# A fused two-layer transformer kernel: the order of projections, logits, keys and gathers at the front of the second attention

## The chip, the cores and the metric

The kernel runs on one core of a Trainium2 chip. The time is that of one execution on the device, in microseconds (us), as the median of several runs. A core has five engines that run side by side and meet only at semaphores: TensorE (PE in the profile; its weight loads are PEld), VectorE (DVE), ScalarE (ACT), GpSimd (POOL) and SyncE (SP), which here only issues DMAs. TensorE writes to PSUM, eight banks of 128 partitions by 512 f32 words; VectorE and ScalarE read them, POOL does not.

## The reference

Two layers on x of 2 x 512 tokens by 256 channels, all float32. Each layer adds to x an attention and a feed-forward part of the layer-normalised x:

```python
x = x + L0_attn(norm(x)) + L0_ffn(norm(x))      # 16 heads of 128, causal; 16 latent experts, top 8
xn = norm(x)
x = x + L1_attn(xn) + L1_ffn(xn)                # 16 heads of 16, see below; 8 experts, top 2
```

The change lies in L1_attn and its neighbourhood:

```python
q, k, v = xn @ Wq.T, xn @ Wk.T, xn @ Wv.T
q, k = rope(q), rope(k)                         # rotation over all 256 channels
memory = einsum(elu(k) + 1, v); mem_out = (elu(q) + 1) @ memory / denominator
attn = softmax(q k^T / 4) @ v                   # per head of 16 channels, not causal
out = (g * mem_out + (1 - g) * attn) @ Wo.T     # g = sigmoid(gate) per head
router_logits = xn @ gate_w.T                   # of L1_ffn: top 2 of 8, softmax over them
```

## The kernel before

There are two batches of 512 tokens, so NT = 8 token tiles of 128, QT = 4 per batch. Products that need nearly full precision are done with operands split into a high and a low fp32r part, three matmuls for one. The order of all work is written out by hand for each engine, and semaphores join the engines.

**Projection.** `l1_tensor_project` (line 1064) runs on TensorE: `project(j)` for j = 0 to 3 makes queries and keys of batch j // 2, transposed, in two banks of 4 to 7; `project_values(j)` makes the values of token tiles 2j and 2j + 1 in bank j, 12 matmuls of 256 columns. Behind `project(3)` stand `project_values(2)` and `project_values(3)`. For each of eight chunks c (batch, query or key, channel half), VectorE multiplies by cosine and sine (two products in `l1_vector_project`, semaphore s_rope), POOL adds the two (`rotate`, s_rot), ScalarE rounds the high part (`high_part`, line 1126, s_hi1), and POOL or VectorE takes the low part (`rotated_lo`). Chunks 2 and 3 are the keys of batch 0, chunks 6 and 7 those of batch 1. ScalarE also copies the values out of PSUM (`copy_values`, line 1117, s_values), and makes elu(.) + 1 with POOL: `l1_lower(i)` (line 1152) is a chain of Relu, Exp, Relu on one chunk, `feature(i)` on POOL the sum.

**The loop of the attention.** Sixteen heads of two batches are PAIRS = 16 pairs of heads, each of 4 query tiles: TILES = 64. `l1_attend_tensor` (line 1305) goes through slots n two at a time. For slot n, a pair of heads has its operands in the ring `pairs`, which SP fills by six DMAs for a pair (`pair_load`, line 1268; it waits for high and low parts of the keys). Slot n makes two scores (`score`, line 1321), each 512 columns into a bank of a ring of three, banks 0 to 2; VectorE takes the maximum of each row (line 1450). The ring also serves the other products in the order of `turns()`. When the 16 maxima columns of two pairs (a quad q) are there, TensorE turns them (`turn_max`, line 1332), ScalarE copies them (line 1428), and SP gathers them as one more row of the pair's operand (`max_load`, line 1283, four DMAs). LAG_T = 13 slots behind, the score is made again, transposed and with its maximum taken off (`turned`, line 1308, L1317), ScalarE takes the exponential (line 1421), and `value_products` multiplies with the values (L1349).

**What stands between the scores.** At the end of a slot pair, TensorE does other pieces:

```python
if n in (0, 2):
    mix1_logits(pe, n // 2)
if n == 4:
    mix1_turn_logits(pe)
if n in (6, 8):
    l1_turn_keys(pe, (n - 6) // 2)
```

`mix1_logits` (line 1688) makes router logits of one batch in bank 5 or 6 (6 matmuls of 512 columns), ScalarE copies them out (line 1701), `mix1_turn_logits` (line 1707) transposes them into bank 7. `l1_turn_keys` (line 1041) transposes the key features of a batch (banks 5, 6 for batch 0 and 3, 4 for batch 1), ScalarE copies them (`l1_copy_keys`, line 1110), and the keyed product `l1_memory` (line 1052, L1059) at slots 10 and 12 multiplies them with the values; VectorE masks the result (`l1_mask_memory`, line 1179) at its slots 11 and 13. Slot 14 waits until VectorE has copied the router logits out of bank 7 (s_lg), which stands behind the second mask. Ahead of the first score, TensorE waits for all eight value copies.

**SP.** `l1_attend_loads` (line 1292) issues pairs 0 to 7, then the maxima of quad 0, three loads of the first weight chunk of the experts (`mix1_first_loads`, line 1624), the maxima of quad 1, and from then on two pairs and a quad in turn. POOL splits that chunk in `mix1_prepare` (line 1661).

Of the kernel before, what the change touches and what calls it, by code (L numbers as in the profile page):

```python
# [17 lines left out]
D = 256  # L18
# [3 lines left out]
NT = TOKENS // P  # L22
QT = SEQ // P
# [20 lines left out]
def program(nc, a):  # L44
    with ExitStack() as ctx:
# [995 lines left out]
        def l1_turn_keys(pe, b):  # L1041
            pe.wait_ge(s_feat, 2 * b + 2)
            if b == 0:
                pe.wait_ge(s_lgT, 2)
            for tt in range(QT):
                for m in range(KC):
                    mm = nc.tensor.transpose(keys_bank[b][tt // 2][:, ((tt % 2) * KC + m) * P:((tt % 2) * KC + m + 1) * P],
                                             L1a["k_feat"][:, KC * b + m, tt * P:(tt + 1) * P], ident[:, :])
                if tt % 2:
                    mm.then_inc(s_kT, 1)  # L1050

        def l1_memory(pe, b):
            pe.wait_ge(s_values, QT * (b + 1))
            pe.wait_ge(s_k_rows, 2 * b + 2)
            turn_free(pe, "keyed", b)
            for m in range(KC):
                st = KC * b + m
                for kt in range(QT):
                    mm = nc.tensor.matmul(turn_bank("keyed", b)[:, m * HM * C:(m + 1) * HM * C], L1a["k_rows"][:, QT * b + kt, m * P:(m + 1) * P],  # L1059
                                          L1a["values"][:, st, kt, :, :].rearrange("p h c -> p (h c)"),  # L1060
                                          start=(kt == 0), stop=(kt == QT - 1))
                mm.then_inc(s_mem_ps, 1)

        def l1_tensor_project(pe):
            def three(out, left, right, k0=True):
                terms = [(l, r) for l, r in ((left[0], right[0]), (left[0], right[1]), (left[1], right[0]))]
                k = 0
                for l, r in terms:
                    for c in range(KC):
                        mm = nc.tensor.matmul(out, l(c), r(c), start=(k == 0), stop=(k == 2 * KC + 1))  # L1070
                        k += 1
                return mm

            def project(j):

                b, w = j // 2, j % 2
                half = slice(b * SEQ, (b + 1) * SEQ)
                pe.wait_ge(s_xnl, 6 + 2 * b)
                if j < 2:
                    pe.wait_ge(s_l1_w, j + 1)  # L1080
                else:
                    pe.wait_ge(s_rope, 4 * (j - 1))
                for m in range(KC):
                    mm = three(bank[4 + 2 * (j % 2) + m][:, :],
                               [lambda c, v=v, m=m: v[:, w, c, m * P:(m + 1) * P] for v in (R1["w_hi"], R1["w_lo"])],
                               [lambda c, v=v: v[:, c, half] for v in (xnT_hi, xnT_lo)])
                mm.then_inc(s_proj1, 1)

            def project_values(j):

                pe.wait_ge(s_xnl, max(6, 5 + j))
                if j == 0:
                    pe.wait_ge(s_l1_w, 3)
                for t in (2 * j, 2 * j + 1):
                    mm = three(bank[j][:, (t % 2) * D:(t % 2 + 1) * D],
                               [lambda c, v=v: v[:, c, t * P:(t + 1) * P] for v in (xnT_hi, xnT_lo)],
                               [lambda c, v=v: v[:, 2, c, :] for v in (R1["w_hi"], R1["w_lo"])])
                mm.then_inc(s_v1, 1)

            project(0)  # L1100
            norm_tensor(pe, 1, 1)
            project(1)
            project_values(0)
            project(2)
            project_values(1)
            project(3)
            project_values(2)
            project_values(3)

        def l1_copy_keys(act, b):  # L1110
            for r in range(2):
# [5 lines left out]
        def l1_scalar_project(act):  # L1117
            def copy_values(j):
                act.wait_ge(s_v1, j + 1)
                for t in (2 * j, 2 * j + 1):  # L1120
                    b, kt = t // QT, t % QT
                    nc.scalar.activation(L1a["values"][:, KC * b:KC * (b + 1), kt, :, 0:DH1],  # L1122
                                         bank[j][:, (t % 2) * D:(t % 2 + 1) * D]
                                         .rearrange("p (m h d) -> p m h d", m=KC, h=HM), ACT.Identity).then_inc(s_values, 1)

            def high_part(c):
# [6 lines left out]
            high_part(1)  # L1133
            copy_values(0)
            high_part(2)
            copy_values(1)
            high_part(3)
            l1_lower(act, 0)
            high_part(4)
            l1_lower(act, 1)  # L1140
            high_part(5)
            copy_values(2)
            high_part(6)
            copy_values(3)
            high_part(7)
            l1_lower(act, 2)
            l1_lower(act, 3)

# [142 lines left out]

        def l1_attend_loads(sp):
            sp.wait_ge(s_ones, 1)
            for g in range(PAIR_RING):
                pair_load(sp, g)
            max_load(sp, 0)
            mix1_first_loads(sp)
            max_load(sp, 1)
            for q in range(2, QUADS):
                if 2 * q + 4 < PAIRS:  # L1300
                    pair_load(sp, 2 * q + 4)
                    pair_load(sp, 2 * q + 5)
                max_load(sp, q)

        def l1_attend_tensor(pe):
            pairs, values, z, row_max, pT = R1["pairs"], L1a["values"], L1b["z"], L1b["row_max"], L1p["pT"]

            def turned(t):
# [48 lines left out]
                    mm = nc.tensor.transpose(turn_bank("z", q)[:, i * P:(i + 1) * P], z[:, i * P:(i + 1) * P], ident[:, :])  # L1357
                mm.then_inc(s_zT1, 1)

            pe.wait_ge(s_values, NT)  # L1360
            for n in range(0, SLOTS, 2):
                t = n - LAG_T
                if n == LAG_T - 1:
# [19 lines left out]
                    gate_step(0, 0, 0, first=True)  # L1383
                if z_quad(n, Z_TURN) is not None:
                    turn_z(z_quad(n, Z_TURN))
                for kind, i in MIX_TURNS.get(n, []):
                    if kind == "keyed":
                        l1_memory(pe, i)
# [4 lines left out]
                    else:  # L1393
                        mix1_turn_weights(pe, i)
                if n in (0, 2):
                    mix1_logits(pe, n // 2)
                if n == 4:
                    mix1_turn_logits(pe)
                if n in (6, 8):
                    l1_turn_keys(pe, (n - 6) // 2)  # L1400

        def l1_attend_scalar(act):
            for n in range(SLOTS):
                if n == 0:
                    mix1_logits_turned_out(act)
                    nc.scalar.activation(L1a["gate"], L1a["gate"], ACT.Exp, scale=-1.0).then_inc(s_gates, 1)
                    l1_copy_keys(act, 0)
                    l1_lower(act, 4)
                    l1_lower(act, 5)
                    l1_copy_keys(act, 1)  # L1410
                if n == LAG_MAX + 1:
                    l1_lower(act, 6)
                    l1_lower(act, 7)
                if n == LAG_T:
# [508 lines left out]
        def _(pe):  # L1923
# [22 lines left out]
            attn_tensor_slot(pe, GROUPS, 3, tail=True, steps=(0,))  # L1946
            mix0_tensor(pe)
            norm_tensor(pe, 1, 0)
            l1_tensor_project(pe)
            l1_attend_tensor(pe)  # L1950
            mix1_tensor(pe)

        @block.scalar
# [152 lines left out]
```

## Time and profile before

| | us |
|---|---|
| median of 3 runs | 741.56 (739.66 to 742.14) |
| profiled execution, its own time | 743.16 |
| span of its profile | 741.2 |
| TensorE busy, matmuls | 688.7 (93%) |
| TensorE busy, weight loads | 528.7 (71%) |
| VectorE busy | 461.0 (62%) |
| ScalarE busy | 378.4 (51%) |
| GpSimd busy | 336.9 (45%) |

Times of instructions are counted from the start of the span. The layer-0 part ends near 457; the second normalisation and the projections of layer 1 reach to 487.8, the loop of the second attention from 490.8 to about 622, and the experts of layer 1 go to the end. A busy TensorE is not one at its peak: its clock has two levels, 1.2 and 2.4 GHz, and the granted clock (PEclk) says as a share of 2.4 GHz which one a stretch had.

### The profile page before, as it was taken

The numbers are of one execution on the slowest core, as the hardware profiler recorded it, in microseconds if no ns is written. First come the engines' busy times: TensorE is split into PE (matmuls) and PEld (weight loads), VectorE is DVE, ScalarE is ACT, GpSimd is POOL, SyncE is SP. The second block draws the span as 40 slices with busy tenths as digits, with TensorE's granted clock in tenths as the row PEclk, the third lists the DMA queues.
The fourth block names the chain that finished last, engine by engine and source line by source line (L and its number), as shares of the span: only waits on it lengthen the run. The fifth ranks groups of instructions, "written<-read, shape, count | busy, mean of one in ns | idle before, by whom it ended". The sixth has DMA issues, their size and how long they took to land.

```text
span 741.2 us, 12553 instructions
## 1 busy us (share of the span) xinstructions
PE 688.7 (93%) x3759; PEld 528.7 (71%) x3762; DVE 461.0 (62%) x1143; ACT 378.4 (51%) x778; POOL 336.9 (45%) x410
## 2 busy tenths in 40 slices
PE   3989999999999999999899998879899998999996
PEld 2778888988888898888877665656343334877775
DVE  6566667576666757676456786756689874233333
ACT  2466556465655646465254763275477675222221
POOL 4556483266625674254142446392100000477774
PEclk9999999999999999999899999896799999999999
DMA  6100010010100300000034650055043102033331
GB/s 224 44 15 30 30 58 1 1 43 17 57 0 3 106 1 0 1 0 1 0 107 154 217 196 3 1 95 97 11 76 64 25 23 81 21 100 100 100 101 60
DMA packets 24100, 41.99 MB, mean 57 GB/s; under 512 B 5976, under 2 KB 12888, under 8 KB 24048
## 3 DMA queue, kind: packets, MB, share of 16 engines
q1 hardware_dynamic: 24048, 41.41, 20.0%
q8 instruction: 19, 0.31, 0.2%
q14 instruction: 33, 0.27, 0.1%
HBM read 33.89 MB, written 1.15 MB: 47 GB/s over the span
## 4 chain that ended last, share of the span: by engine, by line
PE 63%; DVE 12%; issue 11%; ACT 7%; POOL 4%; DMA 1%; SPq 1%; POOLq 1%; ACTq 0%; DVEq 0%
PE bank L332 12%; PE bank L1349 4%; PE bank L1329 4%; PE bank L684 4%; PE bank L1722 3%; POOL rarena L1655 3%; PE bank L294 3%; DVE bank L406 3%; ACT rarena L384 3%; PE bank L263 3%; DVE farena L1450 3%; PE bank L1766 2%; PE bank L280 2%; PE bank L676 2%; PE bank L282 2%
## 5 line engine op out<-in xcount | busy, mean ns | idle before, releaser
L499 POOL TENSOR_TENSOR farena<-farena,small 128x128 f32<-128x128 f32 (+3 forms) x128 | 91.6, 722 | 172.8 <-DVE small L427 170.4
L361 ACT ACTIVATE farena<-bank,small 128x128 f32<-128x128 f32 (+3 forms) x128 | 67.6, 528 | 109.5 <-DVE small L406 108.7
L1450 DVE TENSOR_REDUCE farena<-bank 128x1 f32<-128x512 f32 x128 | 80.0, 684 | 23.6 <-PE bank L1329 23.6
L332 PE MATMUL bank<-xnT_hi,rarena 128*128 128x512 f32 x256 | 84.0, 411 | 1.5 <-DVE xnT_lo L125 1.4
L1421 ACT ACTIVATE farena<-bank 128x1024 f32<-128x1024 f32 x64 | 63.2, 1022 | 32.3 <-PE bank L1317 31.9
L354 ACT ACTIVATE rarena<-bank 128x512 fp32r<-128x512 f32 (+3 forms) x128 | 55.7, 435 | 39.6 <-PE bank L294 39.3
L413 DVE TENSOR_TENSOR rarena<-bank,rarena 128x512 fp32r<-128x512 f32 (+3 forms) x128 | 62.3, 487 | 5.0 <-ACT rarena L354 4.4
L406 DVE CUSTOM_DVE_ANT_0 bank<-bank,mask 128x128 f32<-128x128 f32 (+3 forms) x128 | 62.9, 492 | 2.7 <-PE bank L310 1.9
L438 DVE SCALAR_TENSOR_TENSOR rarena<-bank,small,rarena 128x512 fp32r<-128x512 f32 x64 | 47.7, 745 | 22.7 <-ACT rarena L384 22.7
L1329 PE MATMUL bank<-rarena 48*128 48x512 f32 x128 | 51.2, 497 | 7.2 <-ACT farena L1122 3.0
L1722 PE MATMUL bank<-xnT_hi,rarena 128*128 128x512 f32 x176 | 54.8, 403 | 3.0 <-DVE farena L1582 1.5
L1869 DVE TENSOR_TENSOR farena<-bank,farena 128x512 f32<-128x512 f32 x22 | 15.2, 692 | 66.8 <-PE bank L1722 66.8
L294 PE MATMUL bank<-ident,farena 128*128 128x128 f32 x320 | 56.5, 275 | 0.0
L1329 PEld LDWEIGHTS bank<-rarena 48*128 48x128 f32 x128 | 22.2, 204 | 45.7 <-DVE farena L1450 31.3
L308 PE MATMUL bank<-rarena 128*128 128x128 f32 (+3 forms) x128 | 50.2, 392 | 3.0 <-DVE rarena L438 2.8
L332 PEld LDWEIGHTS bank<-xnT_hi,rarena 128*128 128x128 f32 x256 | 46.8, 194 | 8.2 <-DVE xnT_lo L125 1.8
L263 PE MATMUL bank<-rarena 128*128 128x512 f32 (+3 forms) x128 | 43.5, 340 | 7.7 <-issue 5.7
L1560 POOL TENSOR_TENSOR farena<-farena 128x512 f32<-128x512 f32 x4 | 4.3, 1064 | 102.3 <-DVE farena L1552 102.3
L427 DVE RECIPROCAL small<-small 128x1 f32<-128x1 f32 x128 | 20.7, 162 | 47.2 <-ACT farena L361 47.2
L384 ACT ACTIVATE rarena<-bank,small 128x512 fp32r<-128x512 f32 x64 | 43.9, 685 | 8.7 <-PE bank L332 8.6
L294 PEld LDWEIGHTS bank<-ident,farena 128*128 128x128 f32 x320 | 41.4, 143 | 9.2 <-issue 0.6
L310 PE MATMUL bank<-rarena 128*128 128x128 f32 (+3 forms) x128 | 41.6, 325 | 0.0
(210 smaller groups left out, 1809.4 us busy)
## 6 DMA issues: line engine op xcount, KB each, us to landing
rarena<-routed SPq DMA_DIRECT2D x20, 512.0 KB, 4.1
rarena<-rarena SPq DMA_DIRECT2D x96, 64.0 KB, 2.3
farena<-in_m_chunk SPq DMA_DIRECT2D x33, 128.0 KB, 2.1
farena<-in_w_qk SPq DMA_DIRECT2D x16, 256.0 KB, 2.6
farena<-in_m_expert SPq DMA_DIRECT2D x16, 192.0 KB, 2.6
farena<-in_w_v SPq DMA_DIRECT2D x4, 512.0 KB, 3.3
farena<-in_w_o SPq DMA_DIRECT2D x4, 512.0 KB, 3.3
X<-in_x SPq DMA_DIRECT2D x2, 512.0 KB, 4.4
```

The source lines that it names most:

```text
L263: nc.tensor.matmul(out, v_hi[:, b, kt, hs], pT_hi[:, n, 0:w], start=(kt == 0), stop=False)
L294: mm = nc.tensor.transpose(pT_bank[i % 2][:, (q - i) * P:(q - i + 1) * P], prob[:, uu % 4, tri(q) + i * P:tri(q) + (i + 1) * P], ident[:, :])
L332: mm = nc.tensor.matmul(out, lhs, rhs, start=(m == 0), stop=(m == len(terms) - 1))
L361: nc.scalar.activation(prob[:, uu % 4, tri(i):tri(i) + w], score_bank[i % 2][:, 0:w], ACT.Exp, bias=neg_max[:, i:i + 1], scale=-1.0, accum ...
L384: nc.scalar.activation(out, proj_bank[n % 2][:, :], ACT.Identity, bias=bias).then_inc(s_proj_hi, 1)
L406: nc.vector.tensor_tensor_reduce(out=scores, in0=scores, in1=mask[:, SEQ - (i + 1) * P:SEQ], scale=-1.0, scalar=-ABSENT, op0=ALU.add, op1= ...
L413: nc.vector.tensor_tensor(pT_lo[:, i % 2, 0:w], pT_bank[i % 2][:, 0:w], f(pT_hi[:, i % 2, 0:w]), ALU.subtract).then_inc(s_pT_lo, 1)
L499: nc.gpsimd.tensor_tensor(p, p, row_inv[:, uu % 2, i:i + 1].broadcast_to((P, (i + 1) * P)), ALU.mult).then_inc(s_prob, 1)
L1329: nc.tensor.matmul(turn_bank("score", y)[:, :], pairs[rows, g % PAIR_RING, 0, i * P:(i + 1) * P], pairs[rows, g % PAIR_RING, 1, :], start= ...
L1421: nc.scalar.activation(L1p["pT"][:, t % PROB_RING, :, :], turned_bank[t % 2], ACT.Exp, scale=DH1 ** -0.5).then_inc(s_prob1, 1)
L1450: nc.vector.tensor_reduce(L1b["row_max"][:, q % 2, i, 2 * (n // QT % 2) + j:2 * (n // QT % 2) + j + 1], turn_bank("score", 2 * n + j), X_AXIS,
L1722: mm = nc.tensor.matmul(out, w[:, k, c * P:(c + 1) * P], v[:, c, half], start=(m == 0), stop=(m == 2 * KC + 1))
```

## The change

- Value projections 2 and 3 leave the place behind `project(3)` and go behind the four scores of slots 0 and 2. `values_bank` puts them in banks 3 and 4, since banks 0 to 2 are the ring's by then. Projection 3 of them waits for the rope products that read bank 4.
- The logits move from slots 0 and 2 to 4 and 6, the keys' turn of batch 0 from slot 6 to 8. At slot 10, ahead of keyed product 0, come the keys' turn of batch 1 and the turned logits, before at 8 and 4.
- Ahead of the first score TensorE waits for four value copies, not eight; the other four are waited for at keys' turn 1.
- ScalarE: `high_part(3)`, (4), (5), (6), (7) each come earlier against value copies and lower chains; value copies 2 and 3 go behind `high_part(7)`. Both key copies move from slot 0 to slot 10, behind the copy of the row maxima.
- SP: pairs 0 to 4, maxima 0, pairs 5 to 7, maxima 1, first weight chunk.

```diff
@@ l1_turn_keys @@
             if b == 0:
                 pe.wait_ge(s_lgT, 2)
+            else:
+                pe.wait_ge(s_values, NT)
@@ l1_tensor_project @@
+        values_bank = (bank[0], bank[1], bank[3], bank[4])
...
                 if j == 0:
                     pe.wait_ge(s_l1_w, 3)
+                if j == 3:
+                    pe.wait_ge(s_rope, 12)
                 for t in (2 * j, 2 * j + 1):
-                    mm = three(bank[j][:, (t % 2) * D:(t % 2 + 1) * D],
+                    mm = three(values_bank[j][:, (t % 2) * D:(t % 2 + 1) * D],
...
             project_values(1)
             project(3)
-            project_values(2)
-            project_values(3)
+            return project_values
@@ l1_scalar_project @@
             high_part(1)
             copy_values(0)
             high_part(2)
+            high_part(3)
             copy_values(1)
-            high_part(3)
+            high_part(4)
             l1_lower(act, 0)
-            high_part(4)
+            high_part(5)
             l1_lower(act, 1)
-            high_part(5)
+            high_part(6)
+            high_part(7)
             copy_values(2)
-            high_part(6)
             copy_values(3)
-            high_part(7)
             l1_lower(act, 2)
             l1_lower(act, 3)
@@ l1_attend_loads @@
-            for g in range(PAIR_RING):
+            for g in range(5):
                 pair_load(sp, g)
             max_load(sp, 0)
+            for g in range(5, PAIR_RING):
+                pair_load(sp, g)
+            max_load(sp, 1)
             mix1_first_loads(sp)
-            max_load(sp, 1)
@@ l1_attend_tensor @@
-            pe.wait_ge(s_values, NT)
+            pe.wait_ge(s_values, QT)
             for n in range(0, SLOTS, 2):
...
+                if n == 10:
+                    l1_turn_keys(pe, 1)
+                    mix1_turn_logits(pe)
                 for kind, i in MIX_TURNS.get(n, []):
...
                 if n in (0, 2):
-                    mix1_logits(pe, n // 2)
-                if n == 4:
-                    mix1_turn_logits(pe)
-                if n in (6, 8):
-                    l1_turn_keys(pe, (n - 6) // 2)
+                    project_values(2 + n // 2)
+                if n in (4, 6):
+                    mix1_logits(pe, (n - 4) // 2)
+                if n == 8:
+                    l1_turn_keys(pe, 0)
@@ l1_attend_scalar @@
                 if n == 0:
                     mix1_logits_turned_out(act)
                     nc.scalar.activation(L1a["gate"], L1a["gate"], ACT.Exp, scale=-1.0).then_inc(s_gates, 1)
-                    l1_copy_keys(act, 0)
                     l1_lower(act, 4)
                     l1_lower(act, 5)
+                if n == LAG_MAX + 1:
+                    l1_copy_keys(act, 0)
                     l1_copy_keys(act, 1)
-                if n == LAG_MAX + 1:
                     l1_lower(act, 6)
                     l1_lower(act, 7)
```

## Rows read from the trace of the kernel before

**Rows 1.** Busy time by stretch: stretch, us, engines (instructions), PEclk, DMA share, GB/s
```profile
484.80:522.40 37.60, 29.64 (x129) 20.52 (x127) 21.84 (x42) 21.58 (x41) 23.09 (x22) 0.77 0.52 90
...
502.80:516.40 13.60, 12.81 (x45) 9.31 (x45) 6.56 (x11) 9.53 (x17) 5.09 (x4) 0.50 0.52 86
...
523.60:533.80 10.20, 10.06 (x40) 3.94 (x40) 5.95 (x11) 4.90 (x6) 0.00 (x0) 0.52 0.01 1
```

**Rows 2.** The chain that ended last, 480 to 530: start us, us, what
```profile
482.21 0.66 ACT farena L1122 x2
...
486.90 0.53 ACT farena L1154
...
488.61 0.52 ACT rarena L1129
...
491.39 0.70 DVE farena L1450
...
492.64 2.86 PE bank L1696 x6
...
496.19 0.69 DVE farena L1450
...
497.42 1.60 PE bank L1696 x6
...
499.49 3.08 DVE farena L1450 x5
...
503.31 1.90 PE bank L1047 x8
...
505.98 0.69 DVE farena L1450
...
507.51 1.05 PE bank L1336 x4
...
512.56 3.94 PE bank L1059 x16
...
517.03 1.22 DVE farena L1450 x2
```

**Rows 3.** TensorE in order of time: start us, us, instructions, [idle before <-releaser]
```profile
484.76 0.64 PE L1070 MATMUL bank<-rarena,xnT_hi 128*128 128x256 f32 x4
...
490.79 0.73 PE L1329 MATMUL bank<-rarena 48*128 48x512 f32 x3 [3.00 <-ACT farena L1122]
...
500.66 0.66 PE L1710 MATMUL bank<-ident,farena 8*128 8x8 f32 x8
...
517.16 0.66 PE L1317 MATMUL bank<-rarena 49*128 49x512 f32 x2
...
530.98 1.91 PE L1349 MATMUL bank<-farena 128*17 128x512 f32 x8
...
534.82 1.05 PE L1349 MATMUL bank<-farena 128*17 128x512 f32 x8
...
537.50 1.05 PE L1349 MATMUL bank<-farena 128*17 128x512 f32 x8
```

**Rows 4.** SP's DMA issues in order of time: start us, us, instructions
```profile
481.62 31.16 SPq L1281 DMA_DIRECT2D rarena<-rarena  x48
...
512.83 3.17 SPq L1289 DMA_DIRECT2D rarena<-farena  x4
...
516.04 1.53 SPq L1621 DMA_DIRECT2D farena<-in_m_chunk  x3
...
534.17 7.76 SPq L1281 DMA_DIRECT2D rarena<-rarena  x12
...
543.47 2.70 SPq L1289 DMA_DIRECT2D rarena<-farena  x4
```

**Rows 5.** The page's DMA issues: KB each, us from issue to landing
```profile
rarena<-rarena SPq DMA_DIRECT2D x96, 64.0 KB, 2.3
```

**Rows 6.** POOL in order of time, the fifth and sixth rotation
```profile
485.33 2.56 POOL L998 TENSOR_TENSOR farena<-farena 128x512 f32<-128x512 f32 x2
```

More of the change, by code:

```diff
@@ L1122, in copy_values @@
                     nc.scalar.activation(L1a["values"][:, KC * b:KC * (b + 1), kt, :, 0:DH1],
-                                         bank[j][:, (t % 2) * D:(t % 2 + 1) * D]
+                                         values_bank[j][:, (t % 2) * D:(t % 2 + 1) * D]
                                          .rearrange("p (m h d) -> p m h d", m=KC, h=HM), ACT.Identity).then_inc(s_values, 1)
@@ L1303, in l1_attend_loads, with l1_attend_tensor @@
                 max_load(sp, q)
-        def l1_attend_tensor(pe):
+        def l1_attend_tensor(pe, project_values):
             pairs, values, z, row_max, pT = R1["pairs"], L1a["values"], L1b["z"], L1b["row_max"], L1p["pT"]
@@ L1948, in _ @@
             norm_tensor(pe, 1, 0)
-            l1_tensor_project(pe)
-            l1_attend_tensor(pe)
+            project_values = l1_tensor_project(pe)
+            l1_attend_tensor(pe, project_values)
             mix1_tensor(pe)
```

## The prediction

> **What bounds the kernel now.** I read the stages first, then the chain of work that ended last through the front of the second attention, then each engine in order of time, then the DMA queue. The front, from the last query and key projection to the loop slot in which gathered maxima and turned scores set in, takes 37.6 us at a mean granted clock of 0.77, with TensorE busy 29.6 us, VectorE 21.8, ScalarE 21.6: nothing is full, so waits and the clock set its length [rows 1]. The chain shows how they alternate: a VectorE maximum, a score, a piece of other TensorE work, and again [rows 2]. VectorE's two maxima per loop slot are the loop's rhythm; a piece of TensorE work behind four scores stops it once its three banks are drained. The last two value projections occupy TensorE from 484.76; then it waits 3.00 us, with ScalarE's copies of those values as releaser [rows 3]. Those copies stand behind two chains of Relu, Exp, Relu. So the first maximum starts at 491.39 [rows 2]. Then 25.64 us to the first maximum of slot 12 (517.03) pass for 24 maxima at 0.62 us (five in 3.08), or 15 us of VectorE; the rest is exposed pieces.
>
> **The start of the scores.** The wait for eight value copies becomes one for four. The first copies are over at 482.87 [rows 2]; ahead of the second one now comes one more 0.52 us copy (a high part), so still well under 485. What ends last is another wait. Pair 0 is six of the 48 DMAs that SP issues in 31.16 us, 0.649 each [rows 4]: the sixth goes at 481.62 + 5 x 0.649 = 484.87, and lands 2.3 us later [rows 5], at 487.17. A first score and its maximum are 0.60 us apart (490.79 to 491.39) [rows 2, 3]: 487.77. VectorE also waits for the seventh rotation on POOL, the second of the two that end at 485.33 + 2.56 = 487.89 [rows 6]. First maximum: 487.95, 3.44 us earlier. Each microsecond by which the pair lands later than 487.3 comes off this gain.
>
> **Slots 0 to 6.** The moved pieces: values 2 and 3 take the places of the logits (after slots 0 and 2), the logits those of the turned logits and first keys (4 and 6). Values are 12 matmuls of 256 columns, logits 6 of 512, the same columns, so I price one by the other. Before, logits 0 at the low clock took 2.86 us and that slot pair 491.39 to 496.19 = 4.80; logits 1 at the high clock took 1.60 and its slot pair 3.30 [rows 2].
>
> Slot 0: TensorE will have been idle from 484.76 to 487.17, 2.4 us against 3.00 before, after which logits 0 ran at the low clock. Bounds: 3.3 if the clock stays, 4.8 if it falls again. I take 4.8, the nearest case. Slots 2, 4, 6: 3.3 each, because logits 1, the one piece that comes behind four scores and another such projection, ran at the high level.
>
> The Trainium skill, page "TensorE: Matmul & The Clock Gate", section "What's actually happening", calls the low clock the default that activity releases. Here logits 1 behind logits 0 agree with it; by that rule slot 0, which comes behind a shorter pause and full projections, could cost 3.3, and the sum would be 1.5 lower. The sum goes by the rows.
>
> Together 14.7, so slot 8 starts at 487.95 + 14.7 = 502.65, where before it did at 505.98 [rows 2]: still 3.33 ahead, though two pieces more have been done.
>
> **Slots 8 to 12.** Before, 505.98 to 517.03 = 11.05 us held maxima turn, keys 1, keyed product 0 [rows 2]. Now it holds maxima turn and keys 0, then keys 1, the turned logits and keyed product 0. Added: one more turn of keys, 1.90 [rows 2], and the turned logits, 0.66, which before lay hidden behind maxima [rows 3]. Both are behind slot 10's scores, where VectorE has nothing left: fully exposed, +2.56. Removed: score 22's wait for the row maxima, some 0.4 (507.51 + 1.05 + 1.90 = 510.46, and the keyed product starts at 512.56: 2.1 us for four scores of 512 columns, 1.7 us at 1.2 GHz); and if the clock is still high at slot 8, half of maxima turn 1.05 and keys 1.90, -1.5. In the trace the low clock set in after two slot pairs without a projection, and the 13.6 us from 502.8 to 516.4 ran at 0.50 [rows 1]. Now projections reach to the end of slot 6, so I take the saving: 11.05 + 2.56 - 0.4 - 1.5 = 11.7. Bounds: 11.7 and 13.2. Maximum of slot 12: 514.35, against 517.03, or -2.7.
>
> **What else must not come later.**
> *ScalarE.* Its row-maxima copy stands behind the logits' copies and two Relu-Exp-Relu chains: logits 1 end at 499.25 + 1.2 + 1.6 = 502.1, two copies and the gate 0.8, two chains of 488.61 - 486.90 = 1.71 each [rows 2], so maxima rows at 506.3 to 506.8. Score 22 wants them about then, no stall. Key copies 0 follow, at 508, before the keyed product at 510. No table load is added: the 1.71 us from a chain's first Relu to the copy behind it are three activations and nothing else [rows 2].
> *SP.* Five pairs, then maxima 0. The queue is free at 481.62 + 30 x 0.649 = 501.1, so the gather of maxima goes at 506.8; before, its first issue (512.83) to the first turned score (517.16) took 4.33 [rows 3, 4]: 511.2, with turned scores due near 514.5. That is 3.3 us of cover. Three pairs now sit behind four maxima DMAs (3.17 us [rows 4]): pair 5 is whole by 506.8 + 3.17 + 3.9 + 1.7 = 515.6, and slot 20 scores come near 531 (534.82 before [rows 3]); pairs 6 and 7 follow every 3.9 us, and a pair lasts four slots, 5.4 us or more. The three weight-chunk loads, 1.53 us, move behind maxima 1 and ahead of pair 8: before, pairs 8 and 9 were issued by 534.17 + 7.76 = 541.93 and SP then waited until 543.47 for the next maxima [rows 4], 1.54 us of cover, just enough. POOL's splits of those chunks come some 15 us later, near 533, and POOL has no work from 523.6 to 533.8 [rows 1].
> *New waits.* Value projection 3 waits for a rope product that is over before the rotations at 485.33 [rows 6]. Keys 1 wait for all value copies, which follow projection 3 (about 495.5) by under 1 us. Behind both on TensorE stand only scores; neither stalls.
> After slot 12 the instructions are those of before, in step with VectorE, TensorE and ScalarE, not with any fixed time, so -2.7 should reach the end. Profiled execution 743.16 - 2.7 = 740.5; its difference to the median shown, 741.56, is 1.6, so the median becomes 741.56 - 2.7 = **738.9**.
>
> **The rivals.**
> *Forecast, 0.46:* -1.5 to -4.0, so 737.6 to 740.1.
> *The clock holds, 0.18.* If it stays up over the shorter pause: slot 0 3.3, -1.5 more. The pause before slot 14 was followed by 10.2 us at 0.52 [rows 1]; a slot pair there took 534.82 - 530.98 = 3.84, later 2.68 [rows 3], so three slot pairs spared give 3.5 more. 741.56 - 4.2 = 737.4, or 733.9 with both. For it: projections spread among scores. Against: both pauses remain, the one ahead of slot 0 at 2.4 us. The skill's rule above is this rival's.
> *The clock falls before slot 8's turns, 0.18.* Without the 1.5 saved: -1.2, 740.4, no change to be measured. Transposes and 48-row scores did not hold it at 502.8.
> *The SP order bites, 0.04.* The chunk loads eat their 1.54 us cover and more, every later gather is late by up to 1.5: 741.56 - 2.7 + 1.5 = 740.4.
> *Slower, 0.14: the clock stays low through the front.* Two more projections now break the scores; if the spread pieces do not lift the clock, slots 2, 4 and 6 cost 4.8 and not 3.3, +4.5, and slot 8 saves nothing, +1.5: -2.7 + 6.0 = +3.3, 744.9. It decides from two such pieces: with two low (+3.0) nothing is gained, with all and the turns it is slower. For it: 0.50 for 13.6 us with TensorE 12.8 busy, busy alone is no cover. Against: logits 1 ran at 1.60 us behind only one dense piece.
>
> **How the numbers follow.** 0.3%, or 2.2 us, is about what a measurement of this kernel can tell from no change; faster means under 739.3. Of the forecast's 0.46 some 0.34 lies there, with the holding clock 0.18 and 0.03 of the rest: 0.55. Slower: 0.14. Same: 0.31. The range runs from 735.0 (the holding clock but its last part) to 742.5 (half of what leads to the slower case); it leaves out about 0.05 below and 0.13 above.
>
> **What would show it.** In the changed profile: TensorE idle about 2.4 us ahead of the first score, ended by a pair's DMA; first maximum near 488; slot pairs of some 4.8, 3.3, 3.3, 3.3; no turned score waiting for a gather; first turned score near 514.5; SP idle for 5 us after pair 4. Wrong it would be if a value copy or the row-maxima copy on ScalarE released TensorE late, if projections of 2.8 us show up in slots 2 to 6, or if turned scores wait for DMAs from slot 28 on.

## The result, and the profile after

The changed kernel takes 733.73 us, median of 4 runs (730.54 to 735.12), against 741.85 us of the kernel before run beside it (739.66 to 745.75): ratio 0.989, interval 0.986 to 0.993. Forecast was 738.9, and the time lies under the range of 735.0 to 742.5. Faster was right; the gain is 8.1 us and not 2.7. The profiled execution took 733.25 us with a span of 731.2, 10.0 less than the span of before.

The page of the changed kernel, its busy times and the granted clock by fortieths of the span:

```profile
PE 680.4 (93%) x3762; PEld 525.0 (72%) x3762; DVE 462.2 (63%) x1143; ACT 377.8 (52%) x778; POOL 336.9 (46%) x410
...
PEclk9999999999999999999899999799999999999998
```

TensorE is 8.3 us less busy with nearly the same instructions, and VectorE's busy time hardly moved (461.0 to 462.2): what left is in the main matmul time at the low clock, as the stretches below show. Next, the chain that ended last through the front (start us, us, what):

```profile
484.44 2.34 DMA rarena<-rarena
...
487.49 0.70 DVE farena L1460
...
488.74 2.67 PE bank L1074 x12
...
492.18 0.69 DVE farena L1460
...
493.41 1.62 PE bank L1074 x12
...
495.50 0.69 DVE farena L1460
...
498.81 0.69 DVE farena L1460
...
500.04 1.60 PE bank L1706 x6
...
505.75 0.48 ACT farena L1438
...
506.79 1.02 PE bank L1049 x8
...
508.39 2.06 PE bank L1061 x16
...
510.99 1.23 DVE farena L1460 x2
...
512.35 2.11 PE bank L1061 x16
```

Read against [rows 2]: the front starts with the landing of pair 0's sixth DMA (2.34 us) and the first maximum is at 487.49. Slot 0's value projection takes 2.67 us, slot 2's 1.62 and the logits 1.60. The turn of keys takes 1.02 where it took 1.90, keyed product 0 2.06 where it took 3.94. Slot 12's first maximum is at 510.99. The stretches (us, busy of the engines, PEclk before the last two) say why:

```profile
483.90:516.20 32.30, 23.94 (x130) 16.34 (x128) 21.83 (x42) 22.60 (x42) 19.76 (x16) 0.95 0.47 76
488.90:492.30 3.40, 3.40 (x15) 2.71 (x14) 1.21 (x3) 2.27 (x5) 3.17 (x3) 0.50 0.63 106
492.30:519.80 27.50, 22.01 (x125) 14.32 (x127) 19.61 (x39) 18.25 (x32) 11.68 (x10) 1.00 0.44 71
519.80:523.00 3.20, 3.20 (x16) 1.22 (x8) 2.09 (x4) 0.92 (x1) 0.00 (x0) 0.50 0.39 66
523.00:560.00 37.00, 35.70 (x225) 14.71 (x228) 32.41 (x54) 27.87 (x33) 5.01 (x7) 1.00 0.44 76
```

From 492.3 to 519.8 TensorE had 2.4 GHz throughout; before, 13.6 us of the like stretch ran at 1.2 GHz [rows 1]. The low stretch behind the pause ahead of slot 14 is there again, but 3.2 us long and not 10.2. TensorE and SP in order of time (start us, us, what):

```profile
486.92 0.70 PE L1336 MATMUL bank<-rarena 48*128 48x512 f32 x3 [2.60 <-DMA rarena<-rarena]
...
504.94 0.50 PE L1336 MATMUL bank<-rarena 48*128 48x512 f32 x2
506.28 0.50 PE L1336 MATMUL bank<-rarena 48*128 48x512 f32 x2 [0.84 <-ACT farena L1438]
506.72 1.09 PE L1049 MATMUL bank<-ident,farena 128*128 128x128 f32 x8
...
511.29 0.50 PE L1324 MATMUL bank<-rarena 49*128 49x512 f32 x2
...
516.14 0.50 PE L1324 MATMUL bank<-rarena 49*128 49x512 f32 x2 [1.70 <-DVE farena L1847]
...
519.28 1.61 PE L1356 MATMUL bank<-farena 128*17 128x512 f32 x8
...
523.67 1.05 PE L1356 MATMUL bank<-farena 128*17 128x512 f32 x8
...
526.36 1.05 PE L1356 MATMUL bank<-farena 128*17 128x512 f32 x8
...
540.21 0.72 PE L1324 MATMUL bank<-rarena 49*128 49x512 f32 x3 [0.57 <-DMA rarena<-farena]
```

```profile
481.05 19.53 SPq L1286 DMA_DIRECT2D rarena<-rarena  x30
506.26 2.48 SPq L1294 DMA_DIRECT2D rarena<-farena  x4
508.83 11.84 SPq L1286 DMA_DIRECT2D rarena<-rarena  x18
523.73 2.47 SPq L1294 DMA_DIRECT2D rarena<-farena  x4
526.25 1.54 SPq L1631 DMA_DIRECT2D farena<-in_m_chunk  x3
```

TensorE waits 2.60 us for pair 0 and 1.70 ahead of slot 14. SP issues 30 DMAs, is idle until 506.26, and the gather of maxima is there just when turned score 0 wants it: by the trace's landing times the last of its four DMAs is down at 511.25, and turned score 0 starts at 511.29, 0.25 us behind the score ahead of it. In the same kernel run again the landing is at 512.31 and the turned score at 512.63, 0.01 us behind its score. So there is next to no cover. At 540.21 a turned score waits 0.57 us for a gather, the first one behind the chunk loads.

To compare kernels whose earlier parts differ by chance (the first projection of layer 1 starts at 468.09 before, at 467.16 after), the table counts from that projection to the first maximum of each slot, worked out from VectorE's rows, in one profiled execution each. The ratio is that to the kernel before run beside it, whose median was 739.4 to 741.9:

| kernel | slot 0 | slot 8 | slot 12 | slot 14 | slot 22 | median us | ratio (interval) |
|---|---|---|---|---|---|---|---|
| before | 23.3 | 37.9 | 48.9 | 55.0 | 69.4 | 739.4 to 741.9 | 1 |
| changed | 20.3 | 34.9 | 43.8 | 49.8 | 61.9 | 733.73 | 0.989 (0.986 to 0.993) |
| changed again | 20.1 | 34.9 | 43.7 | 49.7 | 61.9 | 733.68 | 0.991 (0.989 to 0.994) |
| e1 early wait | 20.6 | 32.4 | 43.2 | 57.5 | 73.4 | 742.97 | 1.004 (1.001 to 1.006) |
| e2 paired | 20.0 | 35.7 | 49.2 | 55.2 | 68.0 | 739.79 | 0.998 (0.996 to 1.000) |
| e3 dense before | 23.3 | 39.4 | 49.2 | 56.1 | 70.0 | 740.54 | 0.999 (0.997 to 1.002) |
| e4 old SP | 20.1 | 34.8 | 43.7 | 57.2 | 73.1 | 742.92 | 1.002 (1.000 to 1.004) |
| e5 dense pauses | 20.4 | 33.7 | 42.5 | 48.5 | 59.6 | 729.69 | 0.986 (0.982 to 0.990) |
| e6 logits out first | 20.4 | 34.9 | 43.8 | 48.2 | 59.2 | 730.77 | 0.988 (0.985 to 0.992) |
| e7 chunks first | 19.8 | 34.5 | 45.0 | 51.0 | 65.4 | 733.04 | 0.988 (0.983 to 0.993) |
| e8 pauses gone | 20.1 | 33.4 | 42.2 | 46.6 | 59.0 | 730.08 | 0.986 (0.981 to 0.990) |
| e9 start and SP | 20.3 | 32.3 | 42.7 | 48.7 | 59.8 | 730.99 | 0.987 (0.984 to 0.991) |
| e10 SP alone | 23.4 | 37.9 | 48.9 | 54.9 | 69.3 | 741.27 | 1.002 (0.999 to 1.004) |
| e11 e9 tidied | 21.1 | 34.3 | 44.6 | 49.0 | 61.2 | 731.98 | 0.989 (0.985 to 0.993) |
| e12 logits later | 20.6 | 35.4 | 46.3 | 50.7 | 62.4 | 733.24 | 0.990 (0.988 to 0.992) |
| e13 values back | 20.6 | 35.7 | 44.5 | 50.5 | 64.2 | 737.69 | 0.997 (0.995 to 0.999) |
| e15 old ScalarE | 20.1 | 34.8 | 43.6 | 49.6 | 63.4 | 732.65 | 0.991 (0.987 to 0.994) |

Of the 7.5 us by which slot 22 comes earlier, 3.0 are the start, none is in slots 0 to 8, 2.1 are slots 8 to 12, 0.2 slots 12 to 14, and 2.2 slots 14 to 22. Further on the profiled execution of before waits 0.90 us for a gather at 584.4, with 3.4 us of low clock behind it, and 1.28 us at 608.9; the changed kernel's waits 0.57 us at 540.2 and 0.66 at 576.2. These are single executions, so the 10.0 us between their spans need not equal the medians' 8.1. Nor is each profiled execution near its kernel's median: e13's took 733.86 us (the fastest of ten, median 737.69), e6's 728.46 (median 730.77), e7's 736.17 (median 733.04).

### The profile page after: what moved, and what is told of

Same layout as the page of the kernel before. It is cut to its first block, busy times and chain, and to the rows that moved or that the text cites. A ratio compares the mean times of both kernels' runs of the same rounds, so it can differ in the third digit from the quotient of the medians.

```text
span 731.2 us, 12558 instructions
## 1 busy us (share of the span) xinstructions
PE 680.4 (93%) x3762; PEld 525.0 (72%) x3762; DVE 462.2 (63%) x1143; ACT 377.8 (52%) x778; POOL 336.9 (46%) x410
## 3 DMA queue, kind: packets, MB, share of 16 engines
q1 hardware_dynamic: 24048, 41.41, 20.4%
## 4 chain that ended last, share of the span: by engine, by line
PE 54%; issue 14%; DVE 12%; POOL 9%; ACT 7%; SPq 3%; DMA 2%; POOLq 1%; DVEq 0%; ACTq 0%
PE bank L332 9%; PE bank L684 4%; PE bank L1732 3%; PE bank L1356 3%; POOL rarena L1665 3%; DVE bank L406 3%; ACT rarena L384 3%; PE bank L1776 3%; PE bank L1336 2%; DVE farena L1460 2%; PE bank L294 2%; PE bank L263 2%; PE bank L676 2%; PE bank L677 2%; PE bank L280 2%
## 5 line engine op out<-in xcount | busy, mean ns | idle before, releaser
L1732 PE MATMUL bank<-xnT_hi,rarena 128*128 128x512 f32 x176 | 54.9, 403 | 3.0 <-DVE farena L1592 1.5
L1336 PE MATMUL bank<-rarena 48*128 48x512 f32 x128 | 47.2, 460 | 7.7 <-DVE farena L1460 3.0
L1336 PEld LDWEIGHTS bank<-rarena 48*128 48x128 f32 x128 | 20.4, 189 | 42.7 <-DVE farena L1460 30.0
L384 ACT ACTIVATE rarena<-bank,small 128x512 fp32r<-128x512 f32 x64 | 43.8, 685 | 8.6 <-PE bank L332 8.6
L1665 POOL TENSOR_TENSOR rarena<-farena,scale 128x256 fp32r<-128x256 f32 x33 | 24.8, 750 | 37.8 <-PE bank L1776 22.5
```

The source lines that it names most:

```text
L384: nc.scalar.activation(out, proj_bank[n % 2][:, :], ACT.Identity, bias=bias).then_inc(s_proj_hi, 1)
L1336: nc.tensor.matmul(turn_bank("score", y)[:, :], pairs[rows, g % PAIR_RING, 0, i * P:(i + 1) * P], pairs[rows, g % PAIR_RING, 1, :], start= ...
L1732: mm = nc.tensor.matmul(out, w[:, k, c * P:(c + 1) * P], v[:, c, half], start=(m == 0), stop=(m == 2 * KC + 1))
```

## The experiments

**e1, the early start alone.** The kernel before with these edits (and values 2 and 3 in banks 3 and 4, with their waits):

```diff
-            pe.wait_ge(s_values, NT)
+            pe.wait_ge(s_values, QT)
```

> The kernel before with the early start alone: values 2 and 3 stay behind the last projection but write banks 3 and 4, the scores wait for four value copies, keys 1 for all eight. Logits, keys, ScalarE and SP keep their order. Clock theory (the start gives some 3 us, the rest comes from projections spread over slots 0 to 6, which hold the high clock until slot 12): first maximum at 488.5, 3 us earlier; slots 4 and 6 hold no projection, so the low clock sets in near slot 6 or 8 and keyed product 0 takes near 3.9 us; time 738 to 739.5, some 0.4% under before. Rival, that the early start carries all: about the time of the changed kernel, 733 to 735.

Neither: 742.97 us, slower than before. The first maximum did come 2.7 us earlier and slot 12 5.7 us. Then TensorE stood (its rows in e1, start us, us, what, idle before):

```profile
510.49 0.49 PE L1335 MATMUL bank<-rarena 48*128 48x512 f32 x1 [0.17 <-DVE farena L1189]
516.60 0.80 PE L1323 MATMUL bank<-rarena 49*128 49x512 f32 x2 [5.62 <-DMA rarena<-farena]
...
517.75 3.99 PE L1061 MATMUL bank<-farena 128*128 128x136 f32 x16
523.45 0.80 PE L1323 MATMUL bank<-rarena 49*128 49x512 f32 x2 [1.70 <-DVE farena L1843]
```

Turned score 0 waits 5.62 us for the gather of maxima, which SP issues only behind 48 DMAs for pairs. In the kernel before both came to the same moment (the gather's last DMA landed at 517.11, and the score ahead of turned score 0 started at 517.08), so neither showed as a wait. And the wait costs more than itself: keyed product 1 runs at the low clock in 3.99 us, the low level lasts until 540, and slot 22 is 11.4 us behind the changed kernel's. Low clock there had been before, too: from 499.2 to 509.5, as later in e9.

**e4, the changed kernel with SP's old order.**

```diff
-            for g in range(5):
+            for g in range(PAIR_RING):
                 pair_load(sp, g)
             max_load(sp, 0)
-            for g in range(5, PAIR_RING):
-                pair_load(sp, g)
-            max_load(sp, 1)
             mix1_first_loads(sp)
+            max_load(sp, 1)
```

> The changed kernel with SP's order of before: eight pairs ahead of the maxima of quad 0. If the order of SP matters: the 48 issues end near 512.2, the gather lands near 516.5, and the first turned score, at 511.3 in the changed kernel, waits 4 to 5 us: 737.5 to 739. If it doesn't (gathers hidden anyway): within 1 us of the changed kernel, 733 to 735. The wait would also be a pause of TensorE and could bring the low clock behind it, 2 us more.

742.92 us, more than the 2 us extra allowed for. The wait is there, and the stretch behind it (TensorE's wait, then busy times with the granted clock):

```profile
515.64 0.80 PE L1322 MATMUL bank<-rarena 49*128 49x512 f32 x2 [4.80 <-DMA rarena<-farena]
...
516.79 3.99 PE L1061 MATMUL bank<-farena 128*128 128x136 f32 x16
```

```profile
516.00:538.00 22.00, 20.30 (x77) 10.10 (x77) 10.94 (x23) 8.68 (x9) 3.93 (x6) 0.50 0.10 24
538.00:560.00 22.00, 21.61 (x135) 9.20 (x133) 19.57 (x34) 16.28 (x19) 1.06 (x1) 0.98 0.40 66
```

A wait of 4.80 us, then 22 us at 0.50 with TensorE 20.3 busy. Up to slot 12 this kernel equals the changed one within 0.1 us; from there to slot 22 it loses 11.2. This wait and the clock behind it account for the 9.2 us between the medians; the only later wait for a gather up to 640 is 0.75 us at 586.3, and the changed kernel has two of that size.

**e10, SP's order alone**, the same edit the other way on the kernel before.

> The kernel before with SP's new order alone. In it the first turned score was not waiting for its gather (row maxima copied at 511.4, SP free at 512.8), so an earlier gather finds nothing to release: within 0.3% of before, 739.5 to 742. If the gather did end there: 1 to 2 us faster.

As expected: 741.27 us, ratio 1.002. In its profile the gather is down at 515.26, 2 us before the turned score at 517.35 wants it. Start and gather order are each worth nothing or less alone.

**e9, e1 with SP's new order.** Values 2 and 3 stay behind the last key projection; logits, keys and ScalarE as before.

> The early start of e1 together with SP's new order (five pairs, maxima 0, three pairs, maxima 1, chunks), values 2 and 3 still behind the last projection, logits, keys and ScalarE's order as before. Theory of three conditions (early start, early gather, projections spread): the first turned score no longer waits some 5 us as in e1, slot 14 starts near 52 us after the first projection instead of 57.5; but slots 4 and 6 hold no projection and keyed product 0 runs at the low clock, so it stays 2 to 4 us over the changed kernel: 736 to 738.5. Rival, that start and gather order carry all and the spread nothing: 733 to 735.

730.99 us: under both, and 2.7 us under the changed kernel. My theory of three conditions was wrong in the third; these two edits give all the gain and more. (The changed kernel, run beside it on the same chip, took 732.26 us or more, e9 731.85 or less.) Stretches of e9:

```profile
484.60:499.00 14.40, 12.48 (x67) 8.35 (x66) 11.70 (x20) 10.86 (x23) 14.29 (x12) 1.00 0.62 102
499.00:508.50 9.50, 8.71 (x32) 6.07 (x31) 5.62 (x10) 8.93 (x17) 3.62 (x3) 0.51 0.23 38
508.50:560.00 51.50, 47.60 (x294) 21.60 (x294) 42.62 (x78) 33.37 (x38) 6.49 (x9) 0.99 0.46 78
```

Values 2 and 3 and the logits follow each other nearly without a pause, so slots 0 to 4 run at 2.4 GHz. The low clock does set in behind slot 6, at 499.2, as I had argued, but it meets transposes and most of keyed product 0, not projections, and slot 12 is reached at 42.7 all the same. No low stretch follows the pause ahead of slot 14.

**e13, only the values' move undone** in the changed kernel:

```diff
             project(3)
+            project_values(2)
+            project_values(3)
             return project_values
...
-                if n in (0, 2):
-                    project_values(2 + n // 2)
```

> The changed kernel with value projections 2 and 3 back behind the last key projection, in banks 3 and 4; all the rest of the change kept, so slots 0 and 2 hold nothing but scores. Theory A (moving the values into the slots is a cost, paid back by nothing): they run in the 2.6 us in which TensorE waits for pair 0, TensorE does not pause and slot 0 stays at the high clock, slots 0 and 2 last 2.5 us each and not 4.7 and 3.3; slot 8 starts near 31.8 us after the first projection and not 34.9: 730 to 731.5. Theory B (projections in slots 0 to 6 are needed to hold the clock to slot 12): slots 0 and 2 without one let it fall before slot 6, logits, keys and keyed products at the low level, 733 to 737.

Nearer to theory B, and a little above its 733 to 737: 737.69 us, 4.0 over the changed kernel. TensorE in e13, then its stretches:

```profile
488.52 2.89 PE L1338 MATMUL bank<-rarena 48*128 48x512 f32 x5 [0.62 <-DVE farena L1460]
491.60 2.49 PE L1338 MATMUL bank<-rarena 48*128 48x512 f32 x4 [0.19 <-DVE farena L1460]
494.02 2.08 PE L1706 MATMUL bank<-xnT_hi,rarena 128*128 128x512 f32 x4
...
499.18 2.07 PE L1706 MATMUL bank<-xnT_hi,rarena 128*128 128x512 f32 x4
```

```profile
483.00:492.00 9.00, 7.78 (x40) 5.19 (x38) 7.10 (x13) 8.70 (x18) 8.71 (x8) 1.00 0.62 102
492.00:502.00 10.00, 9.52 (x20) 5.18 (x19) 5.52 (x10) 3.54 (x7) 6.76 (x6) 0.52 0.62 100
```

Slots 0 and 2 do last 2.4 us each, 3.2 us saved. But behind them the clock is at 0.52, the logits take some 2.9 us each, and slots 4 and 6 cost 5.15 us each instead of 3.3. Theory B is borne out only there: from 502.7 the clock is high again, keyed product 0 takes 2.12 us, and slots 8 to 12 last 8.8 us as in the changed kernel. The profiled execution, the fastest of ten, does not show all of the 4.0 us; at slot 22 it is 2.3 us behind. As I read it, with the logits at slots 4 and 6 the values are needed at 0 and 2 to carry the clock to them; with the logits at 0 and 2 (e9) they are not.

**e2, the same pieces in two slots**, the logits of the changed kernel moved up behind the values of slots 0 and 2:

```diff
                 if n in (0, 2):
                     project_values(2 + n // 2)
-                if n in (4, 6):
-                    mix1_logits(pe, (n - 4) // 2)
+                    mix1_logits(pe, n // 2)
```

> The changed kernel with both logits moved up behind the value projections of slots 0 and 2, so that slots 4 and 6 hold no projection; the same work, nothing else moved. Clock theory: the low clock sets in between slots 4 and 8, keys 1.9 us and keyed product 0 3.9 us as in the kernel before, slot 12's first maximum some 3 to 5 us later than in the changed kernel: 737 to 739. Rival, that the order and the early start pay whatever the clock: two long gaps in place of four short ones, 1 to 1.5 us more than the changed kernel, 734.5 to 735.5, with keys near 1.0 and keyed product 0 near 2.1 us.

739.79 us, at and above the clock theory's bound: 6.1 us lost by moving two pieces four slots. Slot 8 is 0.8 us later, slots 8 to 12 take 13.5 us and not 8.8, with the low clock from 503.9 to 517.4, behind the bare scores of slots 4 and 6 (stretches of e2):

```profile
503.00:517.00 14.00, 13.35 (x50) 9.79 (x50) 6.83 (x12) 9.66 (x19) 4.47 (x4) 0.53 0.22 37
...
524.00:531.00 7.00, 6.98 (x28) 2.81 (x24) 4.94 (x8) 3.87 (x4) 0.00 (x0) 0.53 0.02 3
```

**e3, the kernel before with added matmuls**, six of 512 columns in each of slots 4 and 6, whose results nobody reads:

```diff
+                if n in (4, 6):
+                    dense(bank[4][:, :], 6)
```

> The kernel before with six additional matmuls of 512 columns in each of slots 4 and 6, results unused. Clock theory: they cost some 0.8 us of exposed time in slot 4 and 1.5 in slot 6, but hold the high clock, so that maxima turn, keys and keyed product 0 run in half the time (11.05 us from slot 8 to slot 12 become near 7.7): 2 us net gain or more, 737.5 to 740, faster though it does more work. Rival (early start and order pay): only the added work counts, 743 to 745.

Between the two: 740.54 us, no change, with twelve matmuls more. In the profile the low clock sets in at 513.9 and not at 502.7: the maxima turn and the turns of keys run at the high clock, and slots 8 to 10 take 3.4 us and not 5.0. But then score 22 waits for ScalarE's copy of the row maxima, in that order of ScalarE behind key copies and two chains, and the clock falls behind the wait, so that keyed product 0 still takes 3.72 us:

```profile
513.59 0.52 PE L1329 MATMUL bank<-rarena 48*128 48x512 f32 x2 [1.74 <-ACT farena L1434]
```

So dense work did hold the clock longer, but that it pays in time is not shown by this run.

**e5 and e6, the two pauses of the changed kernel.** e5 adds matmuls in both; e6 takes the second away by VectorE's order:

```diff
+            dense(bank[2][:, :], 10)                # ahead of the first score
...
+                    dense(bank[5][:, :], PAUSE)     # 6, ahead of slot 14
```

```diff
-                    l1_mask_memory(dve, 1)
                     mix_gates(dve)
                     mix1_fill(dve)
                     mix1_logits_out(dve)
+                    l1_mask_memory(dve, 1)
```

> The changed kernel with ten additional matmuls of 512 columns, results unused, in TensorE's 2.6 us pause ahead of the first score and six in its 1.7 us pause ahead of slot 14. Clock theory: slot 0's projection runs in 1.5 us and not 2.7, slots 14 to 18 have no low stretch (3 us of it in the changed kernel): 1.2 + 1 to 2 less, 730 to 732. Rival, that pauses do not set the clock: no change or 0.5 us slower, 733.5 to 735.

> The changed kernel with VectorE's gates, fill and copy of the router logits ahead of the mask of keyed product 1, which slot 14 otherwise waits out. If that wait is on the path: slot 14 starts at the end of keyed product 1, 1.6 us earlier, and the pause that was followed by a low stretch is gone, 1 to 2 us more: 730 to 732. If something else (the exponential of the first turned score, a gather) ends there anyway: under 0.5 us, 733 to 734.5.

e5: 729.69 us, e6: 730.77. The theory that the pauses set the clock holds in both, in e5 by a little more than expected. In e5 slot 0's projection runs at the high level and its slot pair takes 3.3 us; no low stretch is left from 483 to 545. In e6 slot 14 starts right behind keyed product 1, 1.6 us earlier, and slots 14 to 22 take 11.1 us and not 12.2. Useless matmuls make the kernel 4 us faster than the changed one.

**e8, e7, e11, e12, e15.** e8 joins the ten matmuls, e6's order and the chunk loads ahead of maxima 1; e7 moves only the chunk loads; e11 is e9 with e6's order and e7's; e12 is e11 with the logits at slots 2 and 4; e15 is the changed kernel with ScalarE's projection part in the order of before.

> The changed kernel with the ten dense matmuls ahead of the first score, the router logits copied out ahead of mask 1, and the chunk loads ahead of maxima 1. If pauses and the clock are what is left in this front: slot 0 near 3.3 us, slot 14 1.6 us earlier, no low stretch, no gather waited for at slot 28: 726.5 to 728.5, the fastest of all. If these overlap: 729 to 730, as e5 or e6 alone.

> The changed kernel with the three chunk loads ahead of maxima 1 instead of behind. Forecast's rival on SP's order: the loads delay pairs 8 and 9 and maxima 2 by 1.5 us, of which the trace of the changed kernel shows a wait of 0.57 us of TensorE near slot 28. If they do: 0.5 us less, 733.2. If the wait has another cause: the same time and the same wait.

> e9 (early start and SP order alone) with the router logits copied out ahead of the mask of keyed product 1, and the chunk loads ahead of maxima 1. Slot 14 some 1.6 us earlier as in e6, 0.5 us less at the gathers of slot 28: 728.5 to 729.5. If the clock takes it back (fewer idle times, no low stretch to spare here): 730 to 731.

> e11 with the logits at slots 2 and 4 and the turned logits at 6. If projections spread towards slot 8 hold the clock for keys and keyed product 0 (low for 9 us in e9): slots 8 to 12 take 8.8 and not 10.4 us, 726.5 to 728. If the order of the pieces is worth nothing beyond their sum: the time of e11, or 0.5 us more, since the turned logits lose their cover.

> The changed kernel with ScalarE's projection part in the order of before (high parts 3 to 7 behind value copies and chains); key copies stay at slot 10. The first scores wait for a pair's DMA, not for ScalarE; value copies 2 now hold up high parts 6 and 7 until 491.3, which only later pairs need (pair 8 at slot 32): within 1.5 us of the changed kernel, 733 to 735. If the order is what let the scores start: first maximum 1 us or more later, and 735 or more.

e8 took 730.08, as e5: slot 14 comes 1.9 us earlier than in e5, but two gathers are waited for (1.16 us at 526.0 and 0.79 at 575.1) and the clock falls behind the first, that of maxima 1, ahead of which the chunk loads now stand. e11 waits for the same gather, 1.01 us.

e7: 733.04, within the spread of the changed kernel; the effect of 0.5 us can't be read. Its profiled execution, of 736.17 us, shows something else. Up to 521, where SP issues the chunk loads, it is the same program as the changed kernel, and yet the low clock set in at 509.1, for 3.4 us in the middle of slots 10 to 12, and again from 519.3 to 529.5, behind the same pause of 1.70 us:

```profile
508.78 3.76 PE L1061 MATMUL bank<-farena 128*128 128x136 f32 x16
...
521.66 1.91 PE L1356 MATMUL bank<-farena 128*17 128x512 f32 x8
...
526.85 1.91 PE L1356 MATMUL bank<-farena 128*17 128x512 f32 x8
```

Keyed product 0 took 3.76 us and not 2.06, and slots 14 to 22 lasted 14.4 us, as in the kernel before, and not 12.2. So the order of the work does not settle by itself where the clock falls; the same instructions can meet it or not.

e11 (731.98) and e12 (733.24) missed what was expected of them and gave nothing over e9. In e11 the 1.6 us of slot 14 are lost again in a wider low stretch ahead of it, 497.5 to 511.1. e12 was to show that logits nearer to slot 8 hold the clock for the keys; with nothing but scores in slot 0 it fell already at 493.7, was high again from 500.6 to 504.0, and keyed product 0 took 3.88 us. e15: 732.65, so ScalarE's order carries nothing that can be measured.

**The changed kernel again.**

> The changed kernel once more, with the kernels it is compared with on the same chip. If its gain lies in where the projections stand and not in how the clock happened to fall in four runs: 732 to 735, high clock from slot 2 to slot 12 again. If luck played a part: nearer 738, and the low clock sets in before slot 12 in this profile.

733.68 us, ratio 0.991, and the same profile to 0.2 us up to slot 22. Of the ten executions nine took 732.26 to 738.05 us and one 747.41. So the gain is not an accident of four runs.

## Why the prediction was wrong, point by point

*The start.* Right. Forecast 3.44 us earlier, ended by a pair's DMA after 2.4 us; measured 3.0 counted from the first projection, after 2.60. (The rotations of [rows 6] are the sixth and seventh, as the prediction takes them, and not the fifth and sixth.)

*Slots 0 to 6.* Right: 14.7 forecast, 14.6 measured, as one slot pair of 4.7 and three of 3.3. The clock fell in slot 0 as before.

*Slots 8 to 12, the step that failed.* Forecast 11.7, bounds 11.7 and 13.2; measured 8.8. I had halved the maxima turn and one turn of keys only, and left the other turn of keys (1.90) and keyed product 0 (3.94) at the low level. At the high level they are 0.9 and 1.9 less: 11.7 - 2.8 = 8.9, the measured term. That the sum closes so well is in part luck: I had struck out score 22's wait and kept the four scores around it at the low level, 1.7 us; they took 1.8 (504.94 to 506.72), with the scores at the high level and 0.84 us of wait. So the lower bound did not hold the case in which all of the stretch is at 2.4 GHz: I let the clock hold to slot 8 by one argument and did not ask what the same argument gives for slot 12. That the spread pieces are worth time is shown by e2 against the changed kernel, 6.1 us of median; that they do not hold the clock in every execution is shown by e7's profile.

*"After slot 12 the instructions are those of before ... so -2.7 should reach the end."* Failed by a further 2.2 us in the two profiles. The low stretch behind the pause ahead of slot 14 was 3.2 us long, before 10.2. I had this in the rival that the clock holds, with 3.5 us for it and 0.18 chance; that rival's lower time, 733.9, is 0.2 from the measured one, but by luck: the clock did not stay up in slot 0, and in place of that 1.5 us came the 2.8 us of slots 8 to 12. Why the same pause was followed by 10.2, 3.2 and, in e9, no low clock is not settled, nor is it shown that the change is the cause, since it was followed by 6.8 us in e15 and by 10.2 in e7; without the pause (e6) or with it filled (e5) there was none.

*SP's order.* The gather landed as forecast, at 511.25 against 511.2, but the cover of 3.3 us was not there, because the front became 3 us faster than forecast and wanted it at 511.29 and not near 514.5. Its worth was not priced at all. I looked at what the new order could delay, not at what the old one would have cost once the front is 3 us shorter. The kernel before had two chains of one length, TensorE's and SP's, and e1 shows the second at 5.6 us of wait and some 12 us of time (742.97 against e9's 730.99).

*The rivals.* That the clock would stay low through the front was refuted: three of the four projections ran in 1.6 us. The chunk loads may have bitten once, 0.57 us of wait at slot 28: with them ahead of maxima 1 that wait is gone in the profiles of e7, e8 and e11, but e8 and e11 wait for maxima 1 instead, and in the time nothing can be measured (e7). ScalarE's row-maxima copy released score 22 after 0.84 us, where I had no stall; it was one of my signs of being wrong.

*What remained unseen:* the move of the values is no gain by itself. Behind the last projection they cost nothing, since TensorE waits there for pair 0 anyway; in the slots they cost 3.2 us and give back the clock for the logits. e9 is the better of the two arrangements, by 2.7 us.

What stood ahead of the falls of the clock that I looked at: a pause (slot 0 of the changed kernel, e4), bare scores (slots 0 and 2 of e13, slots 4 and 6 of e2), or scores and transposes (e9, the kernel before). It is a list and not a rule: ahead of e7's fall at 509.1 stood what stood there in the changed kernel, where the clock held. The Trainium skill, page "TensorE: Matmul & The Clock Gate", section "Part 4: PE-mode transpose", says of bf16 transposes that they do not count as busy time in the way matmuls do, and that the full clock does not engage for them; I had not weighed it. The first no run here tests by itself: in e9, low from 499.2 on, scores stood ahead of the fall beside the transposes, and e2 and e13 fell among scores without one. In the second the measurement differs: once the clock is high, these f32 transposes run at it, eight in 1.02 us and not 1.90.

## What to carry to other kernels

Price every piece of a moved stretch at both clock levels, from rows, and let one assumption on the clock run through the whole stretch; the bound must hold the case in which all of it is at the high level. Before shortening a chain, look for the other chain of the same length that ends at the same instruction: it shows no wait until you move, and here it turned a gain of 3 us into a loss. Pieces of dense work belong into the waits for a transfer, if more dense work follows soon (e9; with bare scores behind them, as in e13 and e12, the clock fell); where none are left, matmuls whose results nobody reads may pay. A clock stretch of one profile is one execution's: profile a kernel twice before a stretch is put down to a change.

## What the runs showed of the hardware that was not expected

- A TensorE that the profile shows busy 20.3 of 22 us was granted 1.2 GHz all the while (e4, 516 to 538; scores, turned scores, value products, transposes), and one busy 22.0 of 27.5 us was granted 2.4 GHz (changed kernel, 492.3 to 519.8, with three projections and two keyed products).
- Ten added matmuls of 512 columns ahead of the first score and six ahead of slot 14 took 4.0 us off the time (733.7 to 729.7).
- One wait of 4.8 us for a gather went with 9.2 us of time, as 22 us of low clock followed it (e4 against the changed kernel).
- Two kernels that are the same program up to 521 us had the low clock from 519.8 to 523.0 (the changed kernel) and from 509.1 to 512.5 and 519.3 to 529.5 (e7).
